# Attention heads in pairs of 128-query units, with GpSimd scaling P, and the batch and head loops written out

## The edit

A unit is now the two heads of a tile with one block of 128 queries, 32 units a batch, the block with most keys first. All unit indices are Python numbers, so the copies of q, k and v go away. Scores of the two heads go to two PSUM banks, from alternating halves of the rows; one mask addition and one maximum on VectorE serve both heads. ScalarE still takes one exponential per head and unit, into one of four buffers. GpSimd scales P in place by the inverse sums; the blocks are then transposed by plain transposes, and one ScalarE copy takes both heads' blocks. The values are multiplied in pieces of 128 columns, alternating between the two heads' halves of the output partitions. TensorE runs the transposes three units behind the scores and the values four behind. The loop over the batches is written out on every engine (it was a hardware loop), and counts that were registers become constants there; the hardware loops inside the second convolution of q and the feed-forwards stay as they are. The order of GpSimd's later weight splits moves behind the scaling.

```diff
-            m.qs = sb("qs", [P, 2, T], scope=inner)
-            m.ks = sb("ks", [P, 2, T], scope=inner)
-            m.vs = sb("vs", [P, 2, NC, P], scope=inner)
-            m.Pm = sb("Pm", [P, 2, NC, T], scope=inner)
-            m.PT = sb("PT", [P, 2, NC, T], scope=inner)
-            m.dg = sb("dg", [P, 2, NC, P], scope=inner)
-            m.nmax = sb("nmax", [P, 2, NC], scope=inner)
-            m.p_sum = sb("p_sum", [P, 2, NC], scope=inner)
-            m.rs = sb("rs", [P, NC], scope=inner)
+            m.Pm = sb("Pm", [P, 4, 2, T], scope=inner)
+            m.PT = sb("PT", [P, 2, 2, T], scope=inner)
+            m.nmax = sb("nmax", [P, 4, 2], scope=inner)
+            m.p_sum = sb("p_sum", [P, 4, 2], scope=inner)
+            m.rs = sb("rs", [P, 4, 2], scope=inner)
...
+def number(eng, i):
+    return i if isinstance(i, int) else eng.snap(i)
...
-        self.tiles = eng.snap(b * N_ALL + j * per)
+        self.tiles = number(eng, b * N_ALL + j * per)
...
+def unit(n):
+    return n // NC, NC - 1 - n % NC
+def in_units(lag_of):
+    last = max(lag_of)
+    for n in range(N_UNITS + last):
+        yield [n - lag if 0 <= n - lag < N_UNITS else None for lag in lag_of]
...
-    def scores(o, hh, i):
-        pe.wait_ge(s.p_ready, o.u + ((hh - 1) * NC + i + 1))
-        if i == 0 and hh % 2 == 0:
-            pe.wait_ge(s.slot_ready, (o.t + (hh // 2 + 1)) * 2)
-        r, tt = hh % 2, hh // 2 % 2
-        half = slice(r * HD, (r + 1) * HD)
-        pe.matmul(m.ps[:, B_S + i, 0:(i + 1) * P], m.qs[half, tt, i * P:(i + 1) * P], m.ks[half, tt, 0:(i + 1) * P],
-                  start=True, stop=True).then_inc(s.s_mm, 1)
-    def transposes(o, hh, i):
-        pe.wait_ge(s.dg_ready, o.u + (hh * NC + i + 2))
-        if hh or i >= 2:
-            pe.wait_ge(s.pt_copied, o.u + (hh * NC + i - 1))
+    first = number(pe, b * N_UNITS)
+    pairs = number(pe, b * MQ)
+    def scores(n):
+        t, i = unit(n)
+        if n % NC == 0:
+            pe.wait_ge(s.q_final, row + (MK + t + 2))
+        if n >= 2:
+            pe.wait_ge(s.p_ready, first + (n - 1))
+        for r in range(2):
+            half = slice(r * HD, (r + 1) * HD)
+            mm = pe.matmul(m.ps[:, B_S + 2 * (n % 2) + r, 0:(i + 1) * P], m.qf[half, t, i * P:(i + 1) * P],
+                           m.kf[half, t // 4, 0:(i + 1) * P], start=True, stop=True)
+        mm.then_inc(s.s_mm, 1)
+    def transposes(n):
+        t, i = unit(n)
+        pe.wait_ge(s.p_scaled, first + (n + 1))
+        if n:
+            pe.wait_ge(s.pt_copied, first + n)
+        for r in range(2):
+            for c in range(i + 1):
+                mm = pe.transpose(m.ps[:, B_PT + r, c * P:(c + 1) * P], m.Pm[:, n % 4, r, c * P:(c + 1) * P], m.ident)
+        mm.then_inc(s.tr_mm, 1)
+    def values(n):
+        t, i = unit(n)
+        pe.wait_ge(s.pt_copied, first + (n + 1))
+        if n == 0:
+            pe.wait_ge(s.v_tok, (b + 1) * 2)
+        if n % NC == 0 and t >= 2:
+            pe.wait_ge(s.o_lo, pairs + t)
         for c in range(i + 1):
-            mm = pe.matmul(m.ps[:, B_PT + i % 2, c * P:(c + 1) * P], m.Pm[:, hh % 2, i, c * P:(c + 1) * P],
-                           m.dg[:, hh % 2, i, :], start=True, stop=True)
-        mm.then_inc(s.tr_mm, 1)
-    def values(o, hh, c):
-        r, tt = hh % 2, hh // 2
-        if c == 0:
-            pe.wait_ge(s.pt_copied, o.u + (hh + 1) * NC)
-            if r == 0:
-                pe.wait_ge(s.v_slot, o.t + (tt + 1))
-                pe.wait_ge(s.o_lo, o.t + 1)
-        mm = pe.matmul(m.ps[r * HD:(r + 1) * HD, B_O + tt, c * P:T], m.vs[:, tt, c, r * HD:(r + 1) * HD],
-                       m.PT[:, hh % 2, c, c * P:T], start=c == 0, stop=c == NC - 1)
-        if c == NC - 1:
-            mm.then_inc(s.pv_mm, 1)
-    start = HeadBody(pe, b, 0)
-    pe.wait_ge(s.slot_ready, (start.t + 1) * 2)
-    for i in range(NC):
-        pe.matmul(m.ps[:, B_S + i, 0:(i + 1) * P], m.qs[0:HD, 0, i * P:(i + 1) * P], m.ks[0:HD, 0, 0:(i + 1) * P],
-                  start=True, stop=True).then_inc(s.s_mm, 1)
-    def heads_body(o, last):
-        for hh in range(4):
-            if not (last and hh == 3):
-                for i in range(NC):
-                    scores(o, hh + 1, i)
-            for step in ("t0", "t1", "v0", "t2", "v1", "t3", "v2", "v3"):
-                i = int(step[1])
-                if step[0] == "t":
-                    transposes(o, hh, i)
-                elif hh:
-                    values(o, hh - 1, i)
-        for c in range(NC):
-            values(o, 3, c)
-    head_bodies(pe, b, heads_body)
+            for r in range(2):
+                d = (t // 4) * P + r * HD
+                mm = pe.matmul(m.ps[r * HD:(r + 1) * HD, B_O + t % 2, i * P:(i + 1) * P], m.vtok[:, c, d:d + HD],
+                               m.PT[:, n % 2, r, c * P:(c + 1) * P], start=c == 0, stop=c == i)
+        mm.then_inc(s.pv_mm, 1)
+    for now, middle, late in in_units((0, 3, 4)):
+        if now is not None:
+            scores(now)
+        if middle is not None:
+            transposes(middle)
+        if late is not None:
+            values(late)
...
-    def exponential(o, hh, i):
-        act.wait_ge(s.s_max, o.u + (hh * NC + i + 1))
-        act.activation(m.Pm[:, hh % 2, i, 0:(i + 1) * P], m.ps[:, B_S + i, 0:(i + 1) * P], ACT.Exp,
-                       bias=m.nmax[:, hh % 2, i:i + 1], accum_out=m.p_sum[:, hh % 2, i:i + 1]
-                       ).then_inc(s.p_ready, 1)
-    def copy(o, hh, i):
-        act.wait_ge(s.tr_mm, o.u + (hh * NC + i + 2))
-        if i == 0:
-            act.wait_ge(s.pv_mm, o.h + (max(hh - 1, 0) + 1))
-        act.activation(m.PT[:, hh % 2, 0:i + 1, i * P:(i + 1) * P],
-                       m.ps[:, B_PT + i % 2, 0:(i + 1) * P].rearrange("p (c q) -> p c q", c=i + 1),
+    first = number(act, b * N_UNITS)
+    def exponentials(n):
+        i = unit(n)[1]
+        act.wait_ge(s.s_max, first + (n + 1))
+        if n >= 4:
+            act.wait_ge(s.tr_mm, first + (n - 2))
+        for r in range(2):
+            ins = act.activation(m.Pm[:, n % 4, r, 0:(i + 1) * P], m.ps[:, B_S + 2 * (n % 2) + r, 0:(i + 1) * P], ACT.Exp,
+                                 bias=m.nmax[:, n % 4, r:r + 1], accum_out=m.p_sum[:, n % 4, r:r + 1])
+        ins.then_inc(s.p_ready, 1)
+    def copy(n):
+        i = unit(n)[1]
+        act.wait_ge(s.tr_mm, first + (n + 2))
+        if n >= 2:
+            act.wait_ge(s.pv_mm, first + n)
+        act.activation(m.PT[:, n % 2, :, 0:(i + 1) * P], m.ps[:, B_PT:B_PT + 2, 0:(i + 1) * P],
                        ACT.Copy).then_inc(s.pt_copied, 1)
-    def out_hi(o, tt):
-        act.wait_ge(s.pv_mm, o.h + (2 * tt + 3))
-        t = number(act, o.i * 2 + tt)
-        act.activation(one(m.oh, t), m.ps[:, B_O + tt, :],
-                       ACT.Copy).then_inc(s.o_hi, 1)
-    start = HeadBody(act, b, 0)
-    for i in range(NC):
-        exponential(start, 0, i)
-    def heads_body(o, last):
-        for hh in range(4):
-            for step in ("e0", "e1", "e2", "c0", "c1", "e3", "c2", "c3"):
-                i = int(step[1])
-                if step[0] == "c":
-                    copy(o, hh, i)
-                elif not (last and hh == 3):
-                    exponential(o, hh + 1, i)
-            if hh == 2:
-                out_hi(o, 0)
-        out_hi(o, 1)
-    head_bodies(act, b, heads_body)
+    def out_hi(t):
+        act.wait_ge(s.pv_mm, first + ((t + 1) * NC + 1))
+        act.activation(m.oh[:, t, :], m.ps[:, B_O + t % 2, :], ACT.Copy).then_inc(s.o_hi, 1)
+    for now, middle, late in in_units((0, 3, 5)):
+        if now is not None:
+            exponentials(now)
+        if middle is not None:
+            copy(middle)
+        if late is not None and late % NC == NC - 1:
+            out_hi(late // NC)
...
-    def slots(o, tt):
-        dve.wait_ge(s.q_final, row + NF + 1)
-        t = number(dve, o.i * 2 + tt)
-        g = number(dve, (o.i * 2 + tt) // 4)
-        dve.tensor_copy(m.qs[:, tt % 2, :], one(m.qf, t)).then_inc(s.slot_ready, 1)
-        dve.tensor_copy(m.ks[:, tt % 2, :], one(m.kf, g)).then_inc(s.slot_ready, 1)
-    def v_slot(o, tt):
-        dve.wait_ge(s.v_tok, (b + 1) * 2)
-        dve.wait_ge(s.pv_mm, o.h + (2 * tt - 1) if tt else o.h + 1)
-        d = number(dve, ((o.i * 2 + tt) // 4) * P)
-        dve.tensor_copy(m.vs[:, tt % 2, :, :], m.vtok[:, :, bass.ds(d, P)]).then_inc(s.v_slot, 1)
-    def maxima(o, hh):
-        for i in range(NC):
-            dve.wait_ge(s.s_mm, o.u + (hh * NC + i + 1))
-            diag = m.ps[:, B_S + i, i * P:(i + 1) * P]
-            dve.tensor_tensor(diag, diag, m.causal[:, :], ALU.add).then_inc(s.s_masked, 1)
-            dve.wait_ge(s.s_masked, o.u + (hh * NC + i + 1))
-            dve.tensor_reduce(m.nmax[:, hh % 2, i:i + 1], m.ps[:, B_S + i, 0:(i + 1) * P], AX.X, ALU.max,
-                              negate=True).then_inc(s.s_max, 1)
-    def diagonals(o, hh):
-        dve.wait_ge(s.p_ready, o.u + (hh + 1) * NC)
```

(163 more changed lines are left out.)

## The program it belongs to

```python
q = _rope(_l2norm(q), cos, sin)        # 16 heads of 64, after two convolutions
k = _rope(_l2norm(k) * key_temp, cos, sin)      # 4 key heads
kg = jnp.repeat(k, N_HEADS // N_KV, axis=1)
vg = jnp.repeat(v, N_HEADS // N_KV, axis=1)
scores = jnp.einsum('bhqd,bhkd->bhqk', q, kg) * scale
scores = jnp.where(causal[None, None], scores, jnp.finfo(scores.dtype).min)
attn = jax.nn.softmax(scores, axis=-1)
out = jnp.einsum('bhqk,bhkd->bhqd', attn, vg)
return out.transpose(0, 2, 1, 3).reshape(B, S, LATENT) @ w_o.T
```

## Where the time went without the edit

| what | value |
|---|---|
| time, median of 3 runs | 3027.03 us (3026.28 to 3027.18) |
| the profiled execution's own time | 3030.26 us |
| span of the profile | 3028.5 us |
| instructions | 49611 |
| granted TensorE clock, mean of the span | 0.964 |
| PE busy | 2833.0 us (94%) |
| DVE busy | 2115.0 us (70%) |
| ACT busy | 1463.3 us (48%) |
| POOL busy | 1325.3 us (44%) |
| chain of waits that ended last, by engine | PE 79%, DVE 10%, issue 5%, ACT 3%, DMA 1% |

### One profiled run, no edit

How to read it: one execution, slowest core, us unless ns; L and a number is a source line. 1 busy time by engine, 2 the same in 40 slices (tenths; PEclk the granted TensorE clock), 3 DMA queues, 4 the chain that set the end, 5 groups by cost and what they waited for, 6 DMA issues and landing times.

```text
span 3028.5 us, 49611 instructions
## 1 busy us (share of the span) xinstructions
PE 2833.0 (94%) x15246; PEld 2214.0 (73%) x15246; DVE 2115.0 (70%) x3284; ACT 1463.3 (48%) x3014; POOL 1325.3 (44%) x924
## 2 busy tenths in 40 slices
PE   6899999999988999898968999999999889989988
PEld 4788888888865777557746888888888657765576
DVE  5799999999944243553567999999999443345445
ACT  5455555555544422443354655655556443224433
POOL 2366666676610444004423666666666014330043
PEclk9899999999988999899989999999999989998999
DMA  3344444444433322005523444444444332220054
GB/s 95 121 159 142 153 148 147 152 151 151 141 95 93 84 83 80 4 0 167 156 63 127 153 158 139 157 143 152 159 142 136 112 86 84 80 76 1 7 184 126
DMA packets 163517, 348.95 MB, mean 115 GB/s; under 512 B 19808, under 2 KB 21600, under 8 KB 162656
## 3 DMA queue, kind: packets, MB, share of 16 engines
q1 hardware_dynamic: 156096, 334.57, 34.5%
q10 hardware_dynamic: 7200, 11.68, 1.1%
HBM read 343.15 MB, written 3.01 MB: 114 GB/s over the span
## 4 chain that ended last, share of the span: by engine, by line
PE 79%; DVE 10%; issue 5%; ACT 3%; DMA 1%; POOL 0%; ACTq 0%; DVEq 0%; POOLq 0%; SPq 0%
PE ps L338 14%; PE ps L340 14%; PE ps L339 14%; PE ps L892 4%; PE ps L914 4%; PE ps L915 3%; PE ps L916 3%; PE ps L1622 3%; PE ps L1634 3%; PE ps L880 3%; PE ps L897 2%; PE ps L1297 2%; PE ps L1613 2%; PE ps L1298 2%; PE ps L868 2%
## 5 line engine op out<-in xcount | busy, mean ns | idle before, releaser
L416 POOL TENSOR_TENSOR w_lo<-raw,w_hi 128x512 fp32r<-128x512 f32 x576 | 843.6, 1473 | 1046.2 <-ACT w_hi L409 1045.8
L409 ACT ACTIVATE w_hi<-raw 128x512 fp32r<-128x512 f32 (+1 forms) x660 | 413.6, 628 | 559.4 <-PE ps L340 278.8
L338 PE MATMUL ps<-xl,w_hi 128*128 128x512 f32 x1472 | 601.1, 408 | 49.8 <-DVE xl L503 26.4
L340 PE MATMUL ps<-xh,w_hi 128*128 128x512 f32 x1472 | 584.1, 397 | 0.0
L339 PE MATMUL ps<-xh,w_lo 128*128 128x512 f32 x1472 | 583.7, 397 | 0.0
L1080 DVE TENSOR_TENSOR_SCAN ps<-eL,ident 128x512 f32<-128x512 f32 x256 | 479.1, 1871 | 0.5
L995 ACT ACTIVATE Xd<-Xk,to_end 128x64 f32<-128x64 f32 x768 | 222.3, 338 | 371.9 <-DVE Xk L1072 371.9
L338 PEld LDWEIGHTS ps<-xl,w_hi 128*128 128x128 f32 x1472 | 282.9, 192 | 118.1 <-issue 37.2
L1192 POOL TENSOR_TENSOR yacc<-yacc,ysq 128x512 f32<-128x512 f32 x112 | 144.6, 1291 | 438.0 <-ACT ysq L1013 438.0
L340 PEld LDWEIGHTS ps<-xh,w_hi 128*128 128x128 f32 x1472 | 282.1, 192 | 61.9
L339 PEld LDWEIGHTS ps<-xh,w_lo 128*128 128x128 f32 x1472 | 283.4, 193 | 55.6 <-issue 0.5
(11 more groups left out here) (238 smaller groups left out, 5128.4 us busy)
## 6 DMA issues: line engine op xcount, KB each, us to landing
raw<-in_wf SPq DMA_DIRECT2D x576, 256.0 KB, 4.2
eL<-step_decay SPq DMA_DIRECT2D x128, 512.0 KB, 4.2
eC<-chunk_decay SPq DMA_DIRECT2D x128, 384.0 KB, 4.5
raw<-in_wi SPq DMA_DIRECT2D x168, 256.0 KB, 2.6
q_scale<-in_q_scales SPq DMA_DIRECT2D x84, 256.0 KB, 3.3
xt<-in_x ACTq DMA_DIRECT2D x3, 1024.0 KB, 7.3
fx<-in_x ACTq DMA_DIRECT2D x2, 1024.0 KB, 4.9
out_x<-xo ACTq DMA_DIRECT2D x8, 256.0 KB, 2.4
```

What stands on the lines that cost most here:

```text
L338: pe.matmul(out, hi, xlo, start=first, stop=False)
L340: return pe.matmul(out, hi, xhi, start=False, stop=last)
L409: act.activation(m.w_hi[:, n % RING, :], src, ACT.Copy).then_inc(s.hi_ready, 1)
L416: pool.tensor_tensor(m.w_lo[:, n % RING, :], src, m.w_hi[:, n % RING, :].bitcast(F32), ALU.subtract).then_inc(s.lo_ready, 1)
```

## Expected

TensorE was taken to bound the two head stages. From 3027 us, 72 for the stages and 9 for the batch loop came off, giving 2946, lowered to 2940 us for possible row-half overlap; range 2900 to 2985.

## Timing with the edit

New time over old: 0.9683, so faster.

The changed kernel takes 2929.76 us (median of 4 runs, 2928.79 to 2936.28) against 3026.98 us before: a ratio of 0.9683, 95% interval 0.9671 to 0.9694, or 97 us less. The profiled execution took 2929.89 us, its span is 2928.1 us.

What follows compares the result with a forecast made beforehand.

Steps and rivals of the forecast that it cites:

- The step that TensorE sets the end of the stage: Head stages: TensorE, busy 134.65 of about 141 us, sets the end until another engine or the chain takes over.
- The prices taken from other stages: TensorE in both head stages: at the scan's prices, transposes cost 53 us instead of 105, values 57 instead of 87.
- The term of the stage: Both head stages: an estimated 105 us each instead of 141, 72 us less for two.
- overlap of the row halves: Scores in the head stages: if alternating row halves overlap, TensorE's work would be about 155 us instead of 195.
- The chain through the engines: Head stages: a unit's path from scores to values, with few PSUM banks, keeps TensorE's full 82 us from coming off.
- The term of the batch loop: Return to the batch loop's start, where ScalarE idled 10.56 us on issue: writing it out saves 9 us.
- The strongest counter-case: GpSimd's in-place scaling costs 8 ns a column, 164 us a batch; kernel at about 3065 us; slower overall given 0.06.

## Afterwards

### Why the prediction was right, and which terms were off

**The main cause.** The kernel became 97 us faster since the attention's head stages, which TensorE bounded, give it far less to do: its busy time in the two stages fell from 270 to 142 us, and the stages from 294 to 199 us, 95 of the 100 us by which the profiled span shrank. At the full clock, a pair of heads took 16.1 us before, with TensorE busy for 15.3, and takes 11.3 now, with TensorE busy for 8.65; over 16 pairs that is 77 of the 95 us. That it is TensorE's work, and not the loops written out or the copies that went away, was tested by giving TensorE two thirds of the shed time back in the changed kernel and keeping all else (second head's scores from the first head's rows, transposes as float32 products with the identity, values of one head after the other): 2993.8 us. A pair at the full clock then took 14.7 us, 1.4 less than before, with 1.3 us less work for TensorE. The written-out heads and the missing copies were not tried alone in the kernel before.

**A second part came with the clock.** Of the other 18 us most go, by an estimate, with TensorE's lower clock of 1.2 GHz, which it was granted for some 31 us of each stage before and some 14 after (mean granted clock 0.90 and 0.93). With the three savings taken back, the two stages of one run differed by 10 us at the lower clock and by 4.6 us in length. At that rate 17 us less are worth some 8 us a stage, 16 in all. The prediction had no term for it, though its window showed the 0.90, and whether TensorE's lighter work is the reason for the higher clock is not shown.

**The step that TensorE sets the end of the stage was right.** Before, it was busy for 134.9 of 147.2 us there, and for 30.55 of 32.24 at the full clock.

**The prices taken from other stages came close.** Plain transposes were forecast at 53 us from the scan's transposes and took 50.7; values at 57 us from the scan's products with alternating output halves and took 49.3. With only the transposes put back as products with the identity, the kernel took 2959.5 us, 30 more.

**The term of the stage was undersized.** The forecast allowed 105 us a stage, an estimate without a sum, 36 less than the 141 us of its window; over stages cut at the same events it is 47.6 less (147.2 to 99.6), 95 in sum instead of 72. The scores were left at 85 us for want of a row, with an overlap of the row halves as a possibility. They do overlap: 54.6 us, and with both heads' scores from one row half an instruction of 512 columns costs 0.49 instead of 0.28 us at full clock. The scores stand on the chain, twice in the round of a pair: with one row half the round took 12.56 us at full clock instead of 11.30, which is 20 us over 16 pairs. That and the clock are each nearly the size of the missing 23 us; how the 23 divide between them is open. The Trainium skill, in "TensorEngine Tiling (Array Packing)", Key Properties, says that different tiles can execute LdWeights and Matmul in parallel. The trace agrees for the matmuls, with a factor of 1.8.

**The chain through the engines does take over, as forecast.** Of the 128 us that TensorE sheds, 95 come off. The stage now goes round in 11.3 us for a pair of heads, through TensorE, VectorE and ScalarE, with TensorE busy for 8.65 of it. With only the copy put ahead of the exponentials on ScalarE, the round fell to 10.0 us and the time to 2920.5, with the same work; the next limit there is GpSimd's scaling.

**The term of the batch loop was wrong.** 9 us were counted from ScalarE's idle 10.56 us at the loop's return. Written out alone, in the kernel before, the batch loop is worth 0.3 to 7 us (ratio 0.9987), and ScalarE still idles 7.33 us there, waiting for VectorE's last outputs: the gap was mostly a wait that the loop hid. The stretch from the first head stage's end to the second batch's layernorm shrank by 2.6 us there, and the first batch's scan began 3.8 us later. In the changed kernel the time between the two stages, which holds the loop's return, is 0.4 us shorter than before. The Trainium skill, in "Runtime: NRT & Kernel Launch", Instruction fetch mechanics, says that a taken branch out of the prefetched pages forces a fetch before execution goes on. No run here shows such a fetch; the runs leave at most those 2.6 us for it.

**The strongest counter-case did not come.** GpSimd would have had to cost 8 ns a column; 512 columns took 1.57 us, 3.1 ns a column. That is more than the 2.4 ns assumed, and it fits into the round: 8.56 of 11.30 us.

The total, 2930 us against the 2940 forecast, came out closer than its terms. The stages gave 23 us more than allowed, the batch boundary at least 2 and up to 9 us less, and 6 us had been taken off ahead for the row halves. These errors partly cancel, and so far the closeness of the number is luck; the range of 2900 to 2985 was wide enough for either.

### What to carry to other kernels

Where an engine is busy for over 90% of a stage, price each of its instructions in the new form by a row of the same form elsewhere in the trace; that gave two of three terms here to within 8 us. Then lay the instructions of one round in the order of each engine's queue and add up the circle that they form, since that, and no engine's sum, sets the pace once the bottleneck is relieved; moving one copy in one queue was worth 9 us. Compare rounds at the same granted clock before you put a gain down to the work: an estimated 16 of the 95 us here came with the clock. An idle stretch with no named releaser is not yet a gain: ask what the engine would have waited for instead.

### What the hardware showed beside this

Two heads of 64 rows each, scored one after the other from opposite halves of the partitions into different banks, overlap without any other request: 0.28 instead of 0.49 us an instruction of 512 columns.

TensorE's granted clock was at its lower level (0.50, 1.2 GHz) for 10 to 24 us near the start of every head stage of every kernel here; in the kernel before it fell twice more in each stage, for 10 and 3 us. When both scores came from the same half, it fell for some 34 us in the middle of a stage, after 44 us at the full clock in which TensorE had been busy for 82 to 91%, and stayed low while TensorE was busy all the time. The kernel with all three savings taken back uses the same half too, was busy for 92 to 100% of each 10 us until 9 us before the end of its first stage, and kept the full clock from about 1237 us to that end. What brings the clock down was not settled.
